# Clears moved between VectorE and GpSimd at the start of an attention layer, and the last unit's query scores moved into its triangular solve

### What does this kernel compute?

```python
x = x + _L0_attn_ref(_layernorm(x), Wq, Wk, Wv, Wb, bb, Wo)
...
q, k = _rope(q, k)                       # q, k, v, beta are projections of the normalised input
s = einsum('bihd,bjhd->bhij', k, k) * scale
p = softmax of s over j < i              # rows without such j are zero
A = p * beta[..., None] + eye(T)
u = solve_triangular(A, v, lower=True)
sc = einsum('bihd,bjhd->bhij', q, k) * scale
attn = softmax of sc over j <= i
o = einsum('bhij,bhjd->bihd', attn, u).reshape(B, T, HID)
return o @ Wo
```

### What does the change do?

It has two parts. In the first, the upper rows of the stacks of unit 0 are cleared by VectorE, ahead of the normalisation, and GpSimd clears those of unit 1; the ones are written as pairs of bf16 in f32 words; and GpSimd clears `XT` and `XR` once all tiles are normalised. In the second, the last unit's query scores are issued between the steps of its own solve (`beside`), their exponentials go into the other half of `E` (`Eq`), and both attends follow the solve. The weights `wo0`, which were loaded into that half, go into `LB`, and are loaded after the last use of `LB`.

```diff
--- before.py
+++ after.py
@@ -40,6 +40,8 @@
 BIG = 32768.0
 
 
+TWO_ONES = 1.0 + 0x3F80 / 2 ** 23
+
 OFF = {0: 0, 1: 512, 3: 896, 2: 1024}
 WIDE = 10 * P
 
@@ -169,7 +171,6 @@
             ropes = early[:, 2048:3072].rearrange("p (a n) -> p a n", a=2)
             parts = early[:, 3072:9216].bitcast(BF16).rearrange("p (a b n) -> p a b n", a=8, b=3)
             wvb = early[:, 9216:9760].rearrange("p (k n) -> p k n", k=KT)
-            wo0 = EE[:, 0, 0, 0:KT * D].rearrange("p (k n) -> p k n", k=KT)
             bb = sba("bb", [P, H])
             VB = sba("VB", [P, NT, D + H])
             AO = sba("AO", [P, NT, D])
@@ -186,6 +187,7 @@
             G = sba("G", [P, SB])
             LB = sba("LB", [P, SB, SB])
             Y = sba("Y", [P, SB, SB])
+            wo0 = LB[:].rearrange("p c e -> p (c e)")[:, 0:KT * D].rearrange("p (k n) -> p k n", k=KT)
             turned = sba("turned", [P, SB, SB])
             tmp = sba("tmp", [P, 2, SB * SB // 8 + SB // 4])
             XT = sba("XT", [P, GH * NI, P])
@@ -203,7 +205,7 @@
             s_pw = [sem("parts_stored0"), sem("parts_stored1")]
             s_stk = [sem("stack_loaded0"), sem("stack_loaded1")]
             s_stq = [sem("q_stack_loaded0"), sem("q_stack_loaded1")]
-            s_ones, s_cb = sem("ones_set"), sem("masks_ready")
+            s_ones, s_cb, s_z0 = sem("ones_set"), sem("masks_ready"), sem("first_rows_zeroed")
             s_v, s_vc = sem("v_projected"), sem("v_copied")
             s_sa, s_sc, s_fd, s_fa = sem("rows_ready"), sem("scores_ready"), sem("maxima_taken"), sem("exps_done")
             s_nms, s_mt, s_mr = sem("maxima_split"), sem("maxima_turned"), sem("maxima_rows")
@@ -226,6 +228,10 @@
             def Eu(u):
                 return EE[:, u % 2]
 
+            def Eq(u):
+
+                return EE[:, u % 2] if u + 1 < UNITS else EE[:, (u + 1) % 2]
+
             def use(c, u):
 
                 if c == 0:
@@ -252,6 +258,10 @@
                 q.wait_ge(s_parts, w + 1)
                 q.dma_start(scr[c, :, hg * P:(hg + 1) * P, b * T:(b + 1) * T].rearrange("t p n -> p t n"),
                             parts[:, w]).then_inc(s_pw[w % 2], 16)
+
+            def upper_rows(c, u):
+
+                return stk[c][KR:P, u % 2].rearrange("p h n -> p (h n)").bitcast(F32)
 
             def load_stack(q, u, c):
                 hg, b = unit(u)
@@ -306,7 +316,7 @@
                     pe.wait_ge(s_vc, 1)
                     project(5)
                     pe.wait_ge(s_rf, 5)
-                    pe.wait_ge(s_ones, 1)
+                    pe.wait_ge(s_ones, 2)
                     pe.wait_ge(s_cb, 1)
 
                     def values():
@@ -428,6 +438,15 @@
                                                        tile_position=(hi.start, lo.start))
                         ins.then_inc(s_pq, 1)
 
+                    def beside(u, heads):
+
+                        if u + 1 < UNITS:
+                            key_scores(u + 1, heads)
+                        else:
+                            pe.wait_ge(s_ml[1], 48 * (u + 1))
+                            for h in heads:
+                                transposed_scores(u, 1, h)
+
                     def solve(u):
 
                         last = u + 1 == UNITS
@@ -443,8 +462,7 @@
                                                                    start=(jt == 0), stop=(jt == it - 1),
                                                                    skip_group_check=True)
                                 ins.then_inc(s_s, 1)
-                                if not last:
-                                    key_scores(u + 1, [2 * it + 1])
+                                beside(u, [2 * it + 1])
                                 pe.wait_ge(s_sn, 3 * u + it)
                                 for hh in range(2):
                                     ins = nc.tensor.transpose(misc[:, 0, hh * P:(hh + 1) * P],
@@ -458,11 +476,10 @@
                                                            R[:, h, :], XT[:, h * NI + it, :], start=True, stop=True,
                                                            skip_group_check=True)
                             ins.then_inc(s_us, 1)
-                            if not last:
-                                if it < NI - 1:
-                                    key_scores(u + 1, [2 * it + 2] if it else [0, 1, 2])
-                                else:
-                                    denominators(u + 1)
+                            if it < NI - 1:
+                                beside(u, [2 * it + 2] if it else [0, 1, 2])
+                            elif not last:
+                                denominators(u + 1)
                             pe.wait_ge(s_un, 4 * u + it + 1)
                             for hh in range(2):
                                 ins = nc.tensor.transpose(misc[:, 1, hh * P:(hh + 1) * P],
@@ -476,7 +493,7 @@
                             for g in range(4):
                                 h, o = 4 * hh + g, OFF[jt]
                                 ins = nc.tensor.matmul(misc[32 * g:32 * g + 32, hh, jt * P:T], U[:, jt, h, :],
-                                                       Eu(u)[:, h, o:o + T - jt * P], start=(jt == 0),
+                                                       Eq(u)[:, h, o:o + T - jt * P], start=(jt == 0),
                                                        stop=(jt == NI - 1), skip_group_check=True)
                         ins.then_inc(s_o, 1)
 
@@ -547,12 +564,18 @@
                             pe.wait_ge(s_mr, 2 * u + 4)
                         pe.wait_ge(s_lv, 8 * (u + 1))
                         solve(u)
+                        if last:
+                            pe.wait_ge(s_uv, 4 * (u + 1))
+                            attend(u, 0)
+                            attend(u, 1)
+                            turn_outputs(u, 0)
+                            turn_outputs(u, 1)
+                            break
                         pe.wait_ge(s_ml[1], 48 * (u + 1))
                         transposed_scores(u, 1, 0)
-                        if not last:
-                            turn_denominators(u + 1)
-                            turn_g(u + 1)
-                            pe.wait_ge(s_g, u + 2)
+                        turn_denominators(u + 1)
+                        turn_g(u + 1)
+                        pe.wait_ge(s_g, u + 2)
                         pe.wait_ge(s_uv, 4 * (u + 1))
                         for h in range(1, GH):
                             transposed_scores(u, 1, h)
@@ -578,6 +601,9 @@
                     link = chain(dve, s_dv)
                     nc.vector.memset(eps[:], EPS).then_inc(s_eps, 1)
                     link(nc.vector.memset(R[:], 0.0))
+                    for c in ("B", "k", "q"):
+                        ins = nc.vector.memset(upper_rows(c, 0), 0.0)
+                    ins.then_inc(s_z0, 1)
                     dve.wait_ge(s_x, 16)
                     dve_norm(dve, link, 0, AO)
                     dve.wait_ge(s_w, 16 * 8)
@@ -803,7 +829,8 @@
                     def exps(u, c, h):
                         k = use(c, u) + h
                         act.wait_ge(s_sc, k + 1)
-                        nc.scalar.activation(Eu(u)[:, h, :], scores[:, k % 2, 0:WIDE], ACT.Exp,
+                        to = Eq(u) if c else Eu(u)
+                        nc.scalar.activation(to[:, h, :], scores[:, k % 2, 0:WIDE], ACT.Exp,
                                              scale=SCALE).then_inc(s_fa, 1)
 
                     def key_softmax(u):
@@ -874,11 +901,14 @@
                             else:
                                 act.wait_ge(s_o, 2 * u)
                             key_softmax(u + 1)
-                        act.wait_ge(s_s, 3 * (u + 1))
+                        if u + 1 < UNITS:
+                            act.wait_ge(s_s, 3 * (u + 1))
                         for h in range(GH):
                             exps(u, 1, h)
-                            if h == 6:
+                            if h == 6 and u + 1 < UNITS:
                                 copy_outputs(u, 0)
+                        if u + 1 == UNITS:
+                            copy_outputs(u, 0)
                         copy_outputs(u, 1)
                     act_transposes(act, 1)
 
@@ -886,19 +916,23 @@
                 def _(pool):
                     link = chain(pool, s_po)
                     def zero_rows(c, u):
-                        link(nc.gpsimd.memset(stk[c][KR:P, u % 2].rearrange("p h n -> p (h n)").bitcast(F32), 0.0))
-
-                    for u in range(2):
-                        for c in ("B", "k", "q"):
-                            zero_rows(c, u)
-                        link(nc.gpsimd.memset(stk["B"][KR:KR + 3, u], 1.0))
+                        link(nc.gpsimd.memset(upper_rows(c, u), 0.0))
+
+                    def one_rows(u):
+                        link(nc.gpsimd.memset(stk["B"][KR:KR + 3, u % 2].rearrange("p h n -> p (h n)").bitcast(F32), TWO_ONES))
```

(13 more changed lines are left out.)

### Where does the old version spend its time?

How to read it: one execution, slowest core, us unless ns; L and a number is a source line. 1 busy time by engine, 2 the same in 40 slices (tenths; PEclk the granted TensorE clock), 3 DMA queues, 4 the chain that set the end, 5 groups by cost and what they waited for, 6 DMA issues and landing times. The chain is left out here.

```text
span 1138.5 us, 16783 instructions
## 1 busy us (share of the span) xinstructions
PE 742.7 (65%) x6078; PEld 528.0 (46%) x6079; DVE 562.3 (49%) x1556; ACT 299.1 (26%) x494; POOL 238.5 (21%) x251
## 2 busy tenths in 40 slices
PE   1967387777767757762054999998004550999980
PEld 1533264355445436442043999997001240566650
DVE  6796985885788582136300333333346551233322
ACT  1005144442542543311021344443002210211110
POOL 8003002111120210001775000004576005000005
PEclk9897689878979965666576999999556765899995
DMA  3691005122340901017934888886232002111113
GB/s 121 98 138 44 0 3 176 29 32 46 133 57 7 397 12 39 1 49 242 392 130 158 302 297 293 291 291 226 66 100 88 1 0 81 36 43 45 46 37 111
DMA packets 71264, 132.53 MB, mean 116 GB/s; under 512 B 11424, under 2 KB 35360, under 8 KB 70176
## 3 DMA queue, kind: packets, MB, share of 16 engines
q1 hardware_dynamic: 59168, 96.92, 28.9%
q0 software_dynamic: 7680, 20.98, 5.7%
q10 hardware_dynamic: 4352, 13.77, 3.2%
HBM read 77.18 MB, written 54.26 MB: 115 GB/s over the span
## 5 line engine op out<-in xcount | busy, mean ns | idle before, releaser
L1096 PE MATMUL scores<-wgu,zero 128*128 128x192 f32 x512 | 101.7, 345 | 2.7 <-DMA wd<-in_wd 2.7
L806 ACT ACTIVATE E<-scores 128x1280 f32<-128x1280 f32 x64 | 77.0, 1237 | 85.2 <-PE scores L354 54.0
L613 DVE TENSOR_REDUCE block_maxima<-scores 128x10 f32<-128x1280 f32 x64 | 92.3, 1486 | 12.5 <-PE scores L338 11.6
L1197 DVE TENSOR_TENSOR val<-sel,scores 128x192 f32<-128x192 f32 x64 | 22.7, 354 | 149.5 <-ACT sel L1239 149.5
L1253 POOL DMA_INDIRECT expert_rows<-xn_moe,scatter_slots x64 | 62.6, 977 | 133.2 <-DVE gather_slots L1173 114.0
L1096 PEld LDWEIGHTS scores<-wgu,zero 128*128 128x128 f32 x512 | 88.9, 204 | 3.2 <-DMA wd<-in_wd 3.1
L1580 PE MATMUL scores<-w,xgT 128*128 x184 | 88.8, 607 | 0.5 <-issue 0.5
L1089 PE MATMUL misc<-cf,xg 128*128 128x128 f32 x256 | 42.2, 290 | 65.2 <-DMA xg<-expert_rows 65.2
L1230 ACT COPY zero<-misc 128x512 f32<-128x512 f32 x64 | 37.5, 586 | 136.2 <-PE misc L1089 136.2
L911 POOL TENSOR_SCALAR_AFFINE_SELECT E<-E 128x256 f32<-128x256 f32 x64 | 27.0, 447 | 219.4 <-ACT E L806 219.3
L1113 PE MATMUL scores<-wd,slot 96*128 96x256 f32 x256 | 68.2, 391 | 0.5 <-ACT slot L1226 0.5
(11 more groups left out here) (232 smaller groups left out, 1526.1 us busy)
## 6 DMA issues: line engine op xcount, KB each, us to landing
expert_rows<-zero SPq DMA_DIRECT2D x32, 512.0 KB, 6.2
xg<-expert_rows SPq DMA_DIRECT2D x64, 256.0 KB, 3.4
expert_outputs<-xnT SPq DMA_DIRECT2D x64, 256.0 KB, 2.9
wgu<-in_wgu SPq DMA_DIRECT2D x32, 384.0 KB, 3.6
w<-in_w ACTq DMA_DIRECT2D x8, 1024.0 KB, 16.5
wd<-in_wd SPq DMA_DIRECT2D x32, 192.0 KB, 3.8
w<-in_w ACTq DMA_DIRECT2D x8, 512.0 KB, 19.0
split_heads<-E SPq DMA_DIRECT2D x8, 384.0 KB, 4.6
```

What stands on the lines that cost most here:

```text
L613: nc.vector.tensor_reduce(bm[:, c, h, :], scores[:, slot, 0:WIDE].rearrange("p (a n) -> p a n", n=P), AX.X, ALU.max).then_inc(s_fd, 1)
L806: nc.scalar.activation(Eu(u)[:, h, :], scores[:, k % 2, 0:WIDE], ACT.Exp, scale=SCALE).then_inc(s_fa, 1)
L1096: ins = nc.tensor.matmul(scores[:, j % 2, t * 2 * F0:(t + 1) * 2 * F0], xgT[:, j % 2, k, t * P:(t + 1) * P], wgu[:, j // GE, j % GE, k, :] ...
```

### How fast was the old version?

| | us |
|---|---|
| median of three runs | 1138.64 |
| the profiled execution's own time | 1140.44 |
| its span in the profile | 1138.5 |
| TensorE busy in the span | 742.7 (65%) |
| VectorE busy | 562.3 (49%) |
| ScalarE busy | 299.1 (26%) |
| GpSimd busy | 238.5 (21%) |

### Did it help?

Change in run time: -2.4%.

| | before, us | after, us |
|---|---|---|
| median of four runs | 1138.74 | 1110.02 |
| lowest to highest | 1136.46 to 1140.22 | 1109.15 to 1114.21 |
| the profiled execution's own time | 1140.44 | 1109.15 |
| its span | 1138.5 | 1107.3 |

The ratio is 0.9757, with a 95% interval of 0.9727 to 0.9786. The forecast was 1120.5 us with a range of 1113 to 1129, so the direction held and the size did not: the change gives 28.7 us by the medians, against 18.

The account below looks back on a forecast made before the run. The prediction took start (bound by VectorE's normalisation, then transposes) and end (last unit's solve, attends, output) as following one another: 9 us less each, together 18, near 1120.5 us, range 1113 to 1129.

Parts of the forecast that it names:

- the second part: End of the path, last unit: output ready at 482.5 instead of 491.61 us, so 9 us less.
- the price of eight heads within the solve: Last unit's solve: three heads in the first step cost about 4 us, five more about 1 each at 1.2 GHz.
- The solve was to end near 473 us: Last unit: expected end of the solve with eight heads of scores inside; scores had begun at 468.67, after the solve.
- The third unit's solve: Counterweight: with such scores inside, granted 0.97 against the last unit's 0.50, first to last copy 12.4 instead of 17.0 us.
- The two attends: Last unit, after the solve: both attends done 6 us later, the output 3.5 us after that, at 482.5.
- The start: Normalisation ends near 15.3 instead of 25.1 us, projections start near 18 instead of 27.15: 9 us less.
- VectorE's three clears: Start: 1.8 us each, ending near 6.7 us; the input's statistics began at 6.44, so 0.3 lost.
- The strongest way to slower: Clock stays 1.2 GHz, heads add 12 us, attends 4.5 each, clears alternate, normalisation gains nothing: 1141 us; slower 0.02.

### Why the prediction had the direction right and the size wrong

The kernel took 1110.02 us, against 1138.74 before and 1120.5 forecast, and the miss lies in the second part of the change. Its main cause: the last unit's scores, put between the steps of its own solve, brought TensorE's granted clock from 0.50 (1.2 GHz) to 1.00 (2.4 GHz) early in that solve, and it was still there in the attends and the output projection. The forecast gave the second part 9 us. With that part alone, from VectorE's first copy in the solve to the start of the next stage (its statistics) it took 38.0 us instead of 58.6, so it is worth 20.5 us. The first part alone is worth 10.8 us, measured to the same start of the next stage.

That the clock has a large share was shown by work of no use: with spare score matmuls at the same places and the real ones still behind the solve, the granted clock was 1.00 in the solve (0.50 without) and the same stretch took 50.1 us instead of 58.4. So 8.3 us come without any overlap. The other 12.1 came only when the real scores stood there and no longer behind the solve; some 1.7 of them are again the clock, in the second attend (2.3 us, against 3.95 with the spare matmuls). Spare matmuls in the first step alone did not hold the clock: it was back at 0.50 for the rest of the solve. In that kernel the second attend and the projection ran at 1.00 all the same, so a solve at the higher clock is not the only way to have it behind the solve; what decides that is not shown.

The step of the prediction that failed is the price of eight heads within the solve and of what follows it, in three places:

- The solve was to end near 473 us on the clock of the kernel before, 3.8 us later than it did. Measured, with the shift of 11.1 us up to the solve taken off, it ended 1.9 us earlier: the block solution of its last step was stored at 456.16 instead of 469.20. The first step did lose 2.9 us to three heads, near the 4 forecast, but the other steps took 14.9 us instead of 19.7. The third unit's solve, with such scores inside it and a clock of 0.97, had stood in the forecast as a counterweight only; it was the better model for the whole: there the copies from the second step on took 12.4 us from the first to the last, in the last unit after the change 12.9, and before it 17.0.
- The two attends were to take 6 us and the output 3.5 after them. They took 4.5 and 2.8, all at 2.4 GHz; before, the second attend alone had taken 4.5, at 1.2 GHz.
- The output projection had no term. From the output to the next stage it took 11.45 us instead of 14.92. It runs the same instructions at another clock (1.00 against a mean of 0.69 in most of that stretch). The change only moves its weights to another buffer, and that is not the reason: with the spare matmuls, and the weights where they were before, it took 11.46 us at 1.00.

These make 5.7 + 2.2 + 3.5 = 11.4 us, which is what separates 9 from 20.5.

The start was right in its mechanism and near in its size: 9 us forecast, 10.8 measured with the first part alone. The eight normalisation instructions took 2.67 us once GpSimd was quiet, and 10.72 us when three clears of 3.5 us were put back beside them, ending 1.75 us after the last. So GpSimd's clears were the excess. The loads that land at that time were not: with a start shortened further (one of the three clears moved on to ScalarE, among other things) the normalisation ran from 10.88 us, ahead of the last landings, and took 2.68 us. The Trainium skill, page "SBUF — State Buffer", section "Who interferes with whom", says that VectorE in a mode that uses both of its ports is locked out for the whole of a GpSimd instruction that was issued first, and that a VectorE instruction with at most one input outside these modes is not. The traces agree as far as they go: up to 3.75 us for one normalisation instruction beside clears of 3.5 us, and 1.76 us for each of VectorE's own clears beside GpSimd's, less than eight times its 0.27 us clear of an eighth of the size, while GpSimd's took 1.80 us with or without them. In which mode an instruction ran no trace shows.

Two small errors in the start work against each other, and the second is the larger. VectorE's three clears ended at 7.79 us and not at 6.7, since 0.38 to 0.49 us passes ahead of each, so the input's statistics began 1.4 us later than before rather than 0.3, and the projections 8.6 us earlier rather than 9. In return the projections themselves were faster: the first sixteen of their instructions took 8.90 us instead of 10.02, and two groups after these 0.7 us less each (at a mean clock of 0.84 from 37 to 48 us, against 0.72 from 47 to 59 us before), so that the first row maxima came 11.2 us earlier.

The strongest way to slower that was named (clock at 1.2 GHz throughout, clears of two engines taking turns) came true in neither half.

What stays open: by the start of the next stage in the traces the change gives 31.6 us, by the medians of its first runs 28.7, and in later runs of the same kernel the ratio was 0.9779 instead of 0.9757. One trace of the changed kernel is 4.2 us behind another at the next stage. These traces place that ahead of the last joins and in the first step of the last solve; what decides it from run to run was not tried.

### What carries over to other kernels?

Read the granted clock by stretch before pricing a move of TensorE work, and price both levels through to the end of the dense stretch, untouched instructions included: here 8.3 of the 20.5 us that the second part gave had nothing to do with overlap. Take as model the stretch that already runs in the way the change will (the third unit), not the old durations of the stretch to be changed. Where VectorE instructions take several times their usual duration, look at what GpSimd is clearing or copying beside them, and move that, rather than the VectorE work.

### What did the runs show of the hardware that was not expected?

Busy time did not tell the clock. In the joins of the last unit TensorE was busy 13.57 of 15 us at a granted 0.50, in the solve behind them 3.42 of 5.2 us at 1.00. Spare matmuls in the joins filled TensorE to 14.00 of 14 us, and the clock was still 0.50 there. The Trainium skill, page "TensorE: Matmul & The Clock Gate", section "Loop structure matters more than you think", says that the loop nest decides whether matmuls stay at the higher clock. This case agrees in so far as what stands between the steps of the solve moved it there from 0.50 to 1.00; that spare matmuls between the steps of the joins did not is a result of the runs alone.

Useless work can shorten a stretch: eight heads of spare matmuls in a solve that waits on other engines shortened the layer by 8.3 us in its trace, while the same kind of work in the joins lengthened them by 4.7. In the time of the whole kernel the first of these was 2.7 us by the medians, with intervals that overlap, so whether it pays there is not settled.
